# Two residual-plus-bias sums on GpSimd, moved behind the reciprocal roots

**Profile.** How to read it: one execution, slowest core, us unless ns; L and a number is a source line. 1 busy time by engine, 2 the same in 40 slices (tenths; PEclk the granted TensorE clock), 3 DMA queues, 4 the chain that set the end, 5 groups by cost and what they waited for, 6 DMA issues and landing times.

```text
span 664.8 us, 12602 instructions
## 1 busy us (share of the span) xinstructions
PE 558.1 (84%) x4440; PEld 502.5 (76%) x4440; DVE 361.0 (54%) x914; ACT 305.5 (46%) x614; POOL 236.1 (36%) x424
## 2 busy tenths in 40 slices
PE   5700778989898989899998989898989998978766
PEld 4700667779797979798897978797979887967646
DVE  3210265685848484856448575758584767473221
ACT  1100113347463736464344737474745574746522
POOL 2001354253625343441515252354444263430100
PEclk9999977599989898997689988999897999999777
DMA  4416523322222222224112222222231323220000
GB/s 99 107 47 172 107 52 70 85 68 69 52 54 58 58 59 58 59 58 101 42 37 45 61 55 58 59 57 61 57 72 43 86 53 76 57 71 27 1 12 13
DMA packets 45674, 41.10 MB, mean 62 GB/s; under 512 B 6268, under 2 KB 44588, under 8 KB 45612
## 3 DMA queue, kind: packets, MB, share of 16 engines
q1 hardware_dynamic: 45612, 40.29, 25.9%
HBM read 6.80 MB, written 1.57 MB: 13 GB/s over the span
## 4 chain that ended last, share of the span: by engine, by line
PE 55%; issue 13%; DVE 9%; SPq 9%; POOL 8%; ACT 3%; DMA 3%; POOLq 0%; DVEq 0%; ACTq 0%
PE front L917 11%; PE back L831 10%; PE back L1073 9%; PE by_key L940 5%; PE by_query L971 5%; PE front L831 4%; DVE xhat L671 3%; SPq L297 3%; PE times_v L957 2%; POOL norm_rstd L394 2%; SPq L293 2%; POOL pad_e L423 2%; SPq L289 2%; PE back L1053 1%; DVE att L750 1%
## 5 line engine op out<-in xcount | busy, mean ns | idle before, releaser
L768 DVE TENSOR_REDUCE row_max<-by_query 128x2 f32<-128x512 f32 x192 | 130.7, 682 | 48.9 <-PE by_query L971 47.7
L530 ACT ACTIVATE probs<-by_key 128x452 f32<-128x452 f32 x192 | 103.5, 543 | 84.9 <-PE by_key L940 84.3
L940 PE MATMUL by_key<-q_stack,k_stack 110*128 110x196 f32 (+1 forms) x384 | 89.7, 331 | 2.2 <-ACT probs L530 1.9
L971 PE MATMUL by_query<-k_stack,q_stack 108*128 108x256 f32 x384 | 84.8, 314 | 8.0 <-DMA q_stack<-rel_lo 7.7
L917 PEld LDWEIGHTS front<-q_grid,rel_heads 96*84 96x84 f32 x896 | 86.9, 181 | 3.8 <-ACT rel_t L556 1.9
L917 PE MATMUL front<-q_grid,rel_heads 96*84 96x32 f32 (+1 forms) x896 | 87.7, 265 | 2.2 <-ACT rel_t L556 1.4
L940 PEld LDWEIGHTS by_key<-q_stack,k_stack 110*128 110x128 f32 x384 | 63.9, 210 | 14.7 <-issue 7.3
L971 PEld LDWEIGHTS by_query<-k_stack,q_stack 108*128 108x128 f32 x384 | 65.5, 213 | 10.0 <-DMA q_stack<-rel_lo 9.5
L1073 PE MATMUL back<-w,hid 128*128 128x192 f32 x384 | 70.9, 337 | 0.4 <-ACT hid L595 0.3
L1073 PEld LDWEIGHTS back<-w,hid 128*128 128x128 f32 x384 | 65.0, 198 | 1.2 <-ACT hid L595 0.8
L831 PE MATMUL back<-xn_hi,w_hi 128*128 128x256 f32 x192 | 61.3, 328 | 2.7 <-DVE xn_hi L678 2.7
(11 more groups left out here) (142 smaller groups left out, 1102.7 us busy)
## 6 DMA issues: line engine op xcount, KB each, us to landing
q_stack<-q_hi SPq DMA_DIRECT2D x64, 96.0 KB
k_stack<-k_hi SPq DMA_DIRECT2D x64, 96.0 KB
q_stack<-rel_hi SPq DMA_DIRECT2D x64, 84.0 KB
q_stack<-rel_lo SPq DMA_DIRECT2D x64, 84.0 KB
q_stack<-q_lo SPq DMA_DIRECT2D x32, 96.0 KB
k_stack<-k_lo SPq DMA_DIRECT2D x32, 96.0 KB
out<-X SPq DMA_DIRECT2D x8, 192.0 KB, 2.2
k_stack<-xn_hi SPq DMA_DIRECT2D x2, 744.0 KB
```

Source lines behind the costliest of these rows:

```text
L530: act.activation(probs[h % NP][:, :], KB[h % 2][:, 0:KEYS], ACT.Exp).then_inc(s_ex, 1)
L768: dve.tensor_reduce(row_max[:, h, :], QB[h % 2][:, :].rearrange("p (a t) -> p a t", a=TILES), AX, ALU.max).then_inc(s_smax, 1)
L940: last = pe.matmul(KB[h % 2][:, lo:hi], k_stack[par][0:ROWS, h, c * P:(c + 1) * P], q_stack[par][0:ROWS, h, 0:hi - lo], start=True, stop=True)
L971: last = pe.matmul(QB[h % 2][:, a * TOK:(a + 1) * TOK], q_stack[par][0:R_MAX, h, a * P:(a + 1) * P], k_stack[par][0:R_MAX, h, :], start=Tr ...
```

**Timings so far.**

- median of 3 runs: 670.36 us (660.64 to 671.58)
- profiled execution: 666.7 us, span 664.8 us
- TensorE matmul busy: 558.1 us, 84%
- TensorE weight loads busy: 502.5 us, 76%
- VectorE busy: 361.0 us, 54%
- ScalarE busy: 305.5 us, 46%
- GpSimd busy: 236.1 us, 36%
- mean granted TensorE clock: 0.902 of full speed
- chain that ended last: PE 55%, issue 13%, DVE 9%, DMA issue 9%, GpSimd 8%

**Task.**

```python
xn = layer_norm(x) * w + b
win = windows(pad(xn), 14)                  # four windows of 14x14, mostly padding in three
q, k, v = heads(win @ qkv_w + qkv_b)        # 12 heads of 16
attn = softmax(q * scale @ k.T + rel_h + rel_w)
x = x + unwindow(attn @ v) @ proj_w + proj_b
x = x + gelu(layer_norm2(x) @ fc1_w + fc1_b) @ fc2_w + fc2_b
```

**Patch.** Three ticks of GpSimd's table change. The projection bias moves from behind the padding weights to right behind the root of norm 1, the fc2 bias from behind the padding join to right behind the root of norm 2, and so ahead of `k_lo` and `q_lo`. Each add still waits for the `xhat` made from that root. The one-time widening of the norm bias (`norm_b`, with the rounding of constant rows) moves ahead of the first root.

```diff
-POOL_AT = dict(norm_b=-45, root1=-46, proj_bias=-32, pad_shift=23, pad_join=30, pad_arg=59, pad_mul=59, pad_sum=66,
-               pad_out=78, fc2_bias=128, root2=121, q_lo=-21, k_lo=-22, rel0=-6, rel1=-4)
+POOL_AT = dict(norm_b=-47, root1=-46, proj_bias=-46, pad_shift=23, pad_join=30, pad_arg=59, pad_mul=59, pad_sum=66,
+               pad_out=78, fc2_bias=121, root2=121, q_lo=-21, k_lo=-22, rel0=-6, rel1=-4)
```

**Effect.** The kernel now needs 5.5% less time.

The changed kernel takes 629.71 us (median of 4 runs, 624.58 to 633.15). Beside it the kernel before took 668.19 us; the ratio is 0.945, 95% interval 0.934 to 0.957. The profiled execution took 630.07 us, span 628.0 us.

A forecast was written before the change was run, and what follows sets the result against it. TensorE, busy 84% of the span, was taken to bound the kernel. 670.4 - 14.4 us for the multiply is 656; with a little from the clock, 654 us, range 638 to 666.

The forecast's parts named there:

- The collision: Second normalisation: VectorE's last multiply of `xhat` takes turns at SBUF with GpSimd's `k_lo`; alone, 0.55 us, mean was 1001 ns.
- The shorter wait: TensorE's transposes of the second normalisation wait 27.4 us for the `xhat` multiply; 14.4 us of that should go.
- The clock: TensorE's gaps shrink, perhaps with some half-clock stretches (0.52 from 324 to 330 us); counted little, 656 to 654 us.
- The costs: `k_lo` and `q_lo` end about 1.6 us later; covered, as `q_lo` ends at 320.52 and its transfer starts at 325.13.
- The projection sum: Projection bias on GpSimd leaves a place with slack and now delays only the small argument behind it; no size given.

**Why the direction was right and the size wrong.**

The main cause of the outcome, 668.2 to 629.7 us, is that VectorE's last multiply of the second normalisation no longer shares its moment with an SBUF operation of GpSimd. In the kernel before, GpSimd made the reciprocal root and went straight on to `k_lo`, the low part of k, while the multiply was running; the multiply took 1.61 us there and takes 0.56 us alone. TensorE waited for the multiply's result in each of the 16 passes (an image through a block each), and that wait did two things: it cost its own length, and in 8 of the 13 middle passes, those in which `k_lo` ran beside the multiply, TensorE's clock fell to 1.2 GHz for several us of matmuls behind it. A single added wait on GpSimd, which starts `k_lo` behind the multiply and leaves both bias sums in their old places, gave the whole gain: 627.05 us where the kernel before took 662.65.

Point by point:

- **The collision was read rightly.** The forecast took the multiply from a mean of 1001 ns to 551; it went to 554. It supposed that the two engines take turns at SBUF. With the new order kept, but GpSimd's fc2 sum (the addition of the second product's bias to `X`) let loose beside the multiply, the multiply took 1.34 us and the time rose to 648.5 us. The Trainium skill ("GPSIMD Engine Reference", section "Specifications") says that GpSimd shares its SBUF interfaces with VectorE and contends with VectorE's instructions that have two SBUF inputs or run in a two-port mode. The multiply has two SBUF inputs, and the trace agrees: 1.61 against 0.56 us.
- **The shorter wait was sized rightly.** The forecast was 14.4 us; TensorE's wait for the multiply fell from 27.4 to 13.2 us, by 14.2. At full clock a pass shortened from 31.57 to 30.53 us, so the 1.04 us per pass went through to the end and was not lost at a later wait.
- **The clock was the term that failed.** The forecast named the half-clock stretches, saw 0.52 between 324 and 330 us, and then counted "little" for them, 2 us in its sum. They were worth about 25 us, more than the wait. Before the change, in 8 of the 13 middle passes a stretch at half clock began within 3 us behind that wait; the first three of them had some 6.8 us of it each and lasted 34.64 to 34.70 instead of 31.57 us. In the changed kernel none of the 13 had one there. Over the span TensorE's busy time fell by 558.1 - 532.3 = 25.8 us for the same 4440 matmuls. That the gap is the cause was shown by filling it: ten transposes of the identity in each pass, the slow multiply left as it was, gave 638.06 us at a clock of 0.955, with passes of 31.57 us. The clock alone is thus worth about 24.6 us of the 662.65 us that the kernel before took beside that run (22 to 36 us by the interval of the ratio).
- **How it should have been sized.** The trace of before held the answer: the pass from 145.91 to 177.48 us ran at clock 1.00 in 31.57 us and the next two at 0.90 in 34.65 us, with the same instruction counts. The stretches at half clock behind that wait lasted between 3 and 10 us each and some 58 us in all. If 6.8 us of it cost 3.1 us, as in those passes, 58 us cost about 26 us; with the 14 us of the wait that is 40 us, and 38.5 were measured. The agreement is partly luck, since other stretches at half clock changed as well. The Trainium skill ("TensorE: Matmul & The Clock Gate", section "What's actually happening") says that a gate lets through half or all of the clock's pulses by how busy the engine has been; the rows here agree, with stretches at 0.50 (from 181 to 184 us before the change, for one) and at 1.00 of full speed.
- **The costs were covered for TensorE, but the cover is used up.** The forecast let `k_lo` and `q_lo` end 1.6 us later because the DMA transfers that need them started 4.6 us behind `q_lo` in the pass that it showed. (The row that it read, at 325.13 us, is the transfer of `q_hi`, the first of the group that waits for `q_lo` too.) TensorE got no new wait from it: its wait for the last transfers into the same stack, those of `rel_lo`, another low part, was 7.7 us before and 8.4 us after. But in the 13 middle passes the group started 2.1 to 4.6 us behind the end of `q_lo` before the change, and in 12 of the 13 it starts 0.06 or 0.07 us behind it now. SyncE, which issues the transfers, waited there for TensorE's reads of the old stack and now waits for `q_lo` (before, then after; us in total, times, longest us):

```profile
SPq L316 <- PE by_key L940: 60.5, 14, 6.0
...
SPq L316 <- POOL q_lo L479: 14.5, 12, 1.2
```

  By these rows a still later `q_lo` would delay the transfers; what that would cost was not measured.
- **The other half of the change.** The projection sum, the addition of the projection's bias, was called harmless. It is, as far as can be measured, though not because nothing happens there: VectorE's first step of `neg_top`, the negated maxima of the scores, now collides with it (178 to 887 ns in the mean, below). The one-time widening ahead of the first root holds up TensorE's first transposes from 6.2 to 10.7 us after the start. That is nearly all absorbed, because TensorE then waits for a weight transfer, until 66.15 us before the change and 66.71 us after. With the fc2 sum moved alone the kernel took 627.11 us, so the other half brings nothing measurable, and the 2.6 us between the medians lie within the spread of the runs.

What stays open: why 5 of the 13 passes before, three of them with the same gap of 1.77 or 1.78 us (the other two had 1.23 and 1.24 us), kept the full clock; and why it fell behind a gap of 0.70 us in one pass of 13 in each of the two kernels where only `k_lo` or only the fc2 sum had been put behind the multiply.

**What to carry to other kernels.**

Where VectorE's instruction on the path to TensorE takes visibly longer than another of its shape, look at what GpSimd runs at that moment and let GpSimd wait for it; one semaphore wait was worth 5% here. When a gap of TensorE is followed by a stretch of low granted clock, price the gap by comparing whole passes with the same instructions at either clock, and not by its own length. Work that is off the path can be moved into a collision without measurable harm, as `neg_top` was here, but only a run shows that it is off the path. Where a delay is said to be covered, look afterwards at what now releases the covered step.

**What the runs showed of the hardware that was not expected.**

- GpSimd does not slow VectorE down in proportion: VectorE's instruction ends shortly after GpSimd's has, some 0.4 us in the passes shown. Beside `k_lo` (1.26 us) the multiply took 1.61 us, beside the fc2 sum (0.99 us) 1.34 us. It works the other way too: `q_lo`, the low part of q, into whose start the delayed multiply fell, had a mean of 1524 ns before and 1278 ns after.
- An instruction with one tensor input is held up as well. In the changed kernel the projection sum starts beside the first step of `neg_top`, a negation of 128x24 elements from SBUF to SBUF. The instructions of the tile `neg_top` after the change (count: ns min/median/max):

```profile
L796 DVE TENSOR_SCALAR neg_top<-top x16: 178/989/994, 102.6 to 570.0; 128x24 fp32r<-128x24 f32 x16
```

  Before it was 178 or 179 ns each time. That is (887 - 178) ns x 16 = 11.3 us of VectorE that TensorE hardly notices: its wait for `neg_top` is 0.8 us in all.
- A gap of TensorE between 1.75 and 1.78 us, once in a pass of some 31 us, was followed by a fall of the clock in 7 of the 10 middle passes of the kernel before that had one. Behind the gaps of the multiply alone, 0.73 us at most in the middle passes, it fell in none of 13 in the changed kernel and in one of 13 in each of the two kernels with only a half of the change or only the wait.
